# Attention stage: a root per graph, the join as one piece, and earlier copies

### What is the reference?

```python
def _layernorm(x, axis=-1, eps=1e-05):
    m = jnp.mean(x, axis=axis, keepdims=True)
    v = jnp.var(x, axis=axis, keepdims=True)
    return (x - m) / jnp.sqrt(v + eps)
...
        qkv = h @ W                                   # 4 heads of 32
        mask = jnp.where(adj == 0, -jnp.inf, 0.0)
        scores = jnp.einsum('bhid,bhjd->bhij', q, k) / np.sqrt(HEAD_DIM) + mask
        attn = jax.nn.softmax(scores, axis=-1)
        out = jnp.einsum('bhij,bhjd->bhid', attn, v)
...
    x = _layernorm(x + _L3_gnn_ref(x, L3_gnn_W, adj), axis=-1)
```

### Which lines change?

The root of each graph is taken by itself, at unit 7 of the next graph, where the roots of two graphs were taken at unit 10 of every second graph. Division, join and moments run as one piece behind unit 5 of VectorE's list, where they stood behind units 4, 5 and 6, and the joined tile is `res[:, 1]` and no longer the output tile. `leave` follows at unit 9 of every graph. ScalarE's copies of features, queries and keys move from units 7, 9, 11 to 6, 8, 10, VectorE's copy of the values from 14 to 13. The function that now takes the root was there already:

```diff
--- before.py
+++ after.py
@@ -1776,11 +1776,6 @@
                 e.wait_ge(f_pv, HEADS * (b + 1) * T + 2 * HEADS)
                 e.activation(oT, pv[:, :], ACT.Copy).then_inc(f_oc, 1)
 
-            def roots(b):
-
-                e.wait_ge(f_ve, b + 2)
-                e.activation(lve[:, :, 1, :], lve[:, :, 0, :], ACT.Sqrt).then_inc(f_sq, 2)
-
             def body(b, u, first, last):
                 for n in range(UNITS):
                     prob(b, u, n)
@@ -1788,13 +1783,13 @@
                         turned(b, n - 1)
                     if n == 2 and not first:
                         o_copy(b - 1)
-                    if n == 10 and u == 0 and not first:
-                        roots(b - 2)
-                    if n == 7 and not last:
+                    if n == 7 and not first:
+                        norm_scalar(e, f_ve, f_sq, b - 1, 0)
+                    if n == 6 and not last:
                         x_copy(b + 1)
-                    if n == 9 and not last:
+                    if n == 8 and not last:
                         q_copy(b + 1, 1 - u)
-                    if n == 11 and not last:
+                    if n == 10 and not last:
                         k_copy(b + 1, 1 - u)
 
             x_copy(0)
@@ -1802,7 +1797,7 @@
             k_copy(0, 0)
             batches(e, body)
             o_copy(B - 1)
-            roots(B - 2)
+            norm_scalar(e, f_ve, f_sq, B - 1, 0)
 
         def l3_vector(e):
             for first, k in ((f_r, TWO), (f_sc, RING), (f_pt, RING), (f_done, MORE)):
@@ -1830,7 +1825,7 @@
                 e.wait_ge(f_pv, HEADS * (b * T + n // HEADS + 1))
                 e.tensor_copy(turned_to(n), tbank[n % 2][:, :].rearrange("p (j i) -> p j i", j=T)).then_inc(f_ptc[n % 2], 1)
 
-            def divide(b, u):
+            def join(b, u):
 
                 e.wait_ge(f_p, (b + 1) * UNITS + RING)
                 e.reciprocal(rs[u], sm[u]).then_inc(f_rs, 1)
@@ -1840,34 +1835,28 @@
                                 misc[:, :].rearrange("p (a d) -> p a d", d=HD),
                                 rs[u].rearrange("p t h -> p (t h)").unsqueeze(2).to_broadcast([P, T * HEADS, HD]),
                                 ALU.mult).then_inc(f_o, 1)
-
-            def join(b, u):
-
-                e.wait_ge(f_out[u], (b - u) * (16 // 2) + MORE)
                 e.wait_ge(f_o, b + 1 + MORE)
-                e.tensor_tensor(fin[:, u, :, :], res[:, 0, :, :], xa[:, u, :, :], ALU.add).then_inc(f_r, 1)
-
-            def moments(b, u):
-
+                e.tensor_tensor(res[:, 1, :, :], res[:, 0, :, :], xa[:, u, :, :], ALU.add).then_inc(f_r, 1)
                 e.wait_ge(f_r, b + 1 + TWO)
-                st = Steps(e, f_n, b * 3 - u)
+                st = Steps(e, f_n, b * 3)
                 for t in range(T):
-                    ins_ = e.bn_stats(lbs[:, u, t, :], fin[:, u, t, :])
+                    ins_ = e.bn_stats(lbs[:, 0, t, :], res[:, 1, t, :])
                 st(ins_)
                 settle(e)
                 for t in range(T):
-                    ins_ = e.bn_aggr(lmv[:, u, t, :], lbs[:, u, t, :])
+                    ins_ = e.bn_aggr(lmv[:, 0, t, :], lbs[:, 0, t, :])
                 st(ins_)
-                e.tensor_scalar(lve[:, u, 0, :], lmv[:, u, :, 1], EPS, None, ALU.add).then_inc(f_ve, 1)
+                e.tensor_scalar(lve[:, 0, 0, :], lmv[:, 0, :, 1], EPS, None, ALU.add).then_inc(f_ve, 1)
 
             def leave(b, u):
 
-                if u == 0:
-                    e.wait_ge(f_sq, b + 2)
-                    e.reciprocal(lve[:, :, 2, :], lve[:, :, 1, :]).then_inc(f_n, 2)
-                    e.wait_ge(f_n, b * 3 + 6)
+                e.wait_ge(f_sq, b + 1)
+                e.reciprocal(lve[:, 0, 2, :], lve[:, 0, 1, :]).then_inc(f_n, 1)
+                e.wait_ge(f_n, b * 3 + 3)
+
+                e.wait_ge(f_out[u], (b - u) * (16 // 2) + MORE)
                 for t in range(T):
-                    ins_ = e.tensor_scalar(fin[:, u, t, :], fin[:, u, t, :], lmv[:, u, t, 0:1], lve[:, u, 2, t:t + 1],
+                    ins_ = e.tensor_scalar(fin[:, u, t, :], res[:, 1, t, :], lmv[:, 0, t, 0:1], lve[:, 0, 2, t:t + 1],
                                            ALU.subtract, ALU.mult)
                 ins_.then_inc(f_done, 1)
 
@@ -1878,26 +1867,17 @@
                         turned(b, n - 2)
                     if n == 1 and not first:
                         turned(b - 1, UNITS - 1)
-                    if n == 4 and not first:
-                        divide(b - 1, 1 - u)
                     if n == 5 and not first:
                         join(b - 1, 1 - u)
-                    if n == 6 and not first:
-                        moments(b - 1, 1 - u)
-                    if n == 12 and u == 0 and not first:
-                        leave(b - 2, 0)
-                    if n == 13 and u == 0 and not first:
-                        leave(b - 1, 1)
-                    if n == 14 and not last:
+                    if n == 9 and not first:
+                        leave(b - 1, 1 - u)
+                    if n == 13 and not last:
                         v_copy(b + 1, 1 - u)
 
             v_copy(0, 0)
             batches(e, body)
             turned(B - 1, UNITS - 1)
-            divide(B - 1, 1)
             join(B - 1, 1)
-            moments(B - 1, 1)
-            leave(B - 2, 0)
             leave(B - 1, 1)
 
         NW = 9
```

### What did one profiled run look like?

The page is one execution under the profiler, slowest core; times in us unless marked ns, Lnnn a source line. Parts: engine busy times, 40 slices in busy tenths (PEclk is TensorE's granted clock), DMA queues, the critical chain, the costliest instruction groups (busy, mean ns, idle before and its releaser), DMA issues. The chain is left out here.

```text
span 4740.4 us, 88929 instructions
## 1 busy us (share of the span) xinstructions
PE 3822.4 (81%) x27514; PEld 2553.0 (54%) x27514; DVE 3089.1 (65%) x12822; ACT 1244.2 (26%) x4316; POOL 1301.0 (27%) x5439
## 2 busy tenths in 40 slices
PE   6549999999999999999999998999600026778887
PEld 2238888877777766666665444454300024445554
DVE  3455555555555555657777996999999962336555
ACT  1212222222222233333332221222100000126666
POOL 0015555556666666664333000000000000000000
PEclk8869999999999999999999999999855558989988
DMA  1000000000000000000000000000000000000000
GB/s 38 22 26 2 2 2 2 2 2 2 2 2 2 2 2 2 2 2 1 1 1 1 0 0 0 0 0 0 0 0 0 0 8 4 0 2 10 7 7 14
DMA packets 29914, 20.24 MB, mean 4 GB/s; under 512 B 2672, under 2 KB 28784, under 8 KB 29552
## 3 DMA queue, kind: packets, MB, share of 16 engines
q1 hardware_dynamic: 29552, 15.80, 1.1%
HBM read 11.61 MB, written 4.19 MB: 3 GB/s over the span
## 5 line engine op out<-in xcount | busy, mean ns | idle before, releaser
L317 PE MATMUL bank<-below,ones 128*128 128x320 f32 (+2 forms) x1274 | 517.7, 488 | 0.0
L203 PEld LDWEIGHTS bank<-QX,v_col 128*128 128x128 f32 x2550 | 323.0, 189 | 302.7 <-DVE QX L521 292.4
L928 PE MATMUL bank<-junk,fm 128*128 128x512 f32 x1024 | 460.3, 592 | 0.0
L203 PE MATMUL bank<-PW 128*128 128x128 f32 (+13 forms) x2978 | 437.1, 281 | 1.2 <-DVE PW L551 0.4
L203 PE MATMUL bank<-QX,v_col 128*128 128x128 f32 x2550 | 411.8, 291 | 14.2 <-DVE QX L521 3.5
L203 PEld LDWEIGHTS bank<-PW 128*128 128x128 f32 x2978 | 381.7, 190 | 48.9 <-DVE PW L551 44.3
L203 PE MATMUL bank<-sc,ones 128*128 128x128 f32 x1532 | 330.9, 298 | 37.4 <-ACT arena L276 26.5
L2026 PE MATMUL bank<-stats,ones 128*128 128x1 f32 x2 | 0.6, 348 | 444.7 <-DVE stats L1334 444.7
L347 PE MATMUL bank<-X,arena 128*2 128x128 f32 x7392 | 320.3, 273 | 14.0 <-DVE PW L447 5.5
L928 PEld LDWEIGHTS bank<-junk,fm 128*128 128x128 f32 x1024 | 194.6, 190 | 244.9 <-issue 244.9
L495 DVE RECIPROCAL sc<-bank 128x1 f32<-128x1 f32 x372 | 62.7, 169 | 370.3 <-PE bank L203 370.3
(11 more groups left out here) (486 smaller groups left out, 8636.2 us busy)
## 6 DMA issues: line engine op xcount, KB each, us to landing
xs<-in_x SPq DMA_DIRECT2D x32, 256.0 KB, 3.0
out_dram<-arena SPq DMA_DIRECT2D x16, 256.0 KB, 2.3
adj<-in_adj SPq DMA_DIRECT2D x1, 1024.0 KB, 5.8
junk<-in_level_masks SPq DMA_DIRECT2D x1, 896.0 KB, 4.3
arena<-in_L_gnn_alpha_train SPq DMA_DIRECT2D x1, 256.0 KB, 2.7
arena<-in_L_gnn_b SPq DMA_DIRECT2D x4, 64.0 KB, 5.3
arena<-in_L_gnn_W SPq DMA_DIRECT2D x1, 192.0 KB, 2.4
w1raw<-in_L_gnn_W SPq DMA_DIRECT2D x1, 128.0 KB, 4.9
```

The costliest lines, as they stand in the source:

```text
L203: return e.matmul(o, weights, m, **kw)
L317: e.matmul(bank[7][:, 0:width], ones[:, :], below[:, 0, 0:width], start=True, stop=True)
L928: mm = e.matmul(bank[4 + k][:, :], hN[:, k, t, :], BT[:, t, :], start=False, stop=(t == T - 1))
```

### How fast was the old version?

| what | before |
|---|---|
| median of 3 runs | 4743.92 us (4742.43 to 4747.68) |
| the profiled execution | 4743.13 us, span 4740.4 us |
| busy over the span: TensorE, VectorE, ScalarE | 81%, 65%, 26% |
| attention, from 4400 to 4700 us, per 50 us stretch: TensorE, VectorE, ScalarE | 43.95 to 44.18 us, 27.87 to 30.11 us, 30.51 to 34.87 us |
| clock granted in these stretches | 0.86 to 0.97 |

### What was predicted before the run?

TensorE was taken to bound the attention stage. Roots cost 39 us, three gains save 37, the root's move 13 and the end 1: -12 us, leaned a little lower to 4729 us, between 4698 and 4757.

### What happened to the run time?

The kernel needs nearly the same time, 0.46% less.

| | before | after |
|---|---|---|
| median, same chip | 4747.68 us (4742.43 to 4752.29, 5 runs) | 4727.21 us (4722.68 to 4727.92, 5 runs) |
| ratio, 95% interval | 1 | 0.9954 [0.9941, 0.9967] |
| the profiled execution | 4743.13 us, span 4740.4 us | 4727.76 us, span 4725.9 us |

The change makes the kernel about 20 us faster (22 us by the ratio).

A forecast was written before the change was run, and what follows sets the result against it.

The forecast's parts named there:

- TensorE bounds the stage: Attention stage, last 460 us: TensorE about 88% busy, ScalarE 65%, VectorE 60%, so only TensorE's stops or slower clock count.
- Eight more roots at 4.9 us each: Attention loop: seven roots become fifteen, each at the old price of about 4.9 us, some 39 us more.
- The root is covered better at unit 7: Turn, query product and scores can run beneath the root: 4 us in place of 4.9, 13 us less over fifteen.
- The division, one unit later, removes the scores' wait of 1.5 us and about 1 us of half clock: In each graph, a later division no longer holds up the maxima: 1.5 us wait and about 1 us low clock go.
- the join in one piece loses 1 us of that: VectorE's join, run in one piece, gives back about 1 us of each graph's gains.
- The copies remove 0.7 us and much of a like wait: In each graph, the query product's 0.7 us wait for the feature copy goes, and much of one before the values.
- The three gains together: Later division and sooner copies, less the join's loss: about 2.5 us a graph, times fifteen, 37 us less.
- The end saves 1 us: At the kernel's end one leave is saved, about 1 us.
- The strongest way to the slower side: Every root stops TensorE 2 us and halves its clock, the join starves scores: about 4760 us; slower by over 0.2%: 0.20.

### Why was the forecast right in its sum, and which of its steps were wrong?

The forecast was 4729 us, 15 us below the 4743.92 us then known for the kernel before; measured were 4727.21 us, 20 us below 4747.68 us. That it came so near is in part luck: two of its steps failed, and the copies, which it had priced too low, brought what those steps did not.

**The main cause.** The 20 us are what a large gain leaves after a loss, if the parts are taken one after the other: the copies gain 45 us, the root for each graph then loses about 27 us (0.9963 of the kernel before with these two parts, 0.9906 with the copies alone), and the join then adds nothing that can be told (0.9954). The gain is that TensorE no longer stops twice in each graph to wait for ScalarE's copies: 0.74 us before the query product, and 0.74 us (0.31 us in a graph with a root) before the values. Moving the copies one unit sooner on the kernel before, and nothing else, took 45 us off (4738.8 to 4693.97 us). Only about a third of that is the idle time itself: in each graph the waits fell by 1.0 us (3.64 to 2.65), and the rest, mostly time lost to the lower clock, by 2.5 us (2.99 to 0.49), while TensorE's granted clock from 4400 to 4645 us rose from 0.91 to 0.99 of full speed. The loss shows beside both other parts as well: with these in place and the roots still taken in pairs, the kernel took 4704.05 us, against 4727.21 us with a root for each graph. The join in one piece took 13.5 us off when made alone, and made no difference that can be told on top of the copies.

**The parts don't add up.** With a root in every graph, putting the copies back (4728.44 us, 0.9969 of the kernel before) or the join back (4728.63 us, 0.9963) cost nothing that can be told against the whole change (0.9954). So with the copies late again the changed kernel kept about 15 of its 22 us: there the copies are not what the gain hangs on. The late copies brought their 1.48 us of waits back, but TensorE's stop while ScalarE loads its tables for the root shrank from 2.51 to 1.54 us, and less of the work ran at half clock (granted clock 0.98 against 0.95). The root's price depends on the copies as well. Beside the earlier copies a root for each graph cost the 27 us above; with the copies late and the join in one piece it cost nothing that can be told (0.9969 both ways). So the 45 us are the copies' worth while the roots are taken in pairs, and not what they still hold in the changed kernel. The root for each graph without either other part was not run: whether it alone would be a loss or a gain stays open.

**Point by point.**

- *TensorE bounds the stage, and its stops and clock set the time.* Right: without waits and at full clock a graph would take 25.0 us of TensorE (26.77 us less 1.77 us of waits, in a graph without a root with the copies sooner); the kernel before is 6.6 us above that and the changed one 5.7 us, 3.64 and 3.95 us of it waits, with a granted clock of 0.91 and 0.95.
- *Eight more roots at 4.9 us each, less 0.9 us for each of fifteen because the root moves under the query product: 39 - 13 = 26 us of loss.* The sum was measured, beside the other two parts, at 18 us by the ratios to 23 us by the medians (4704.05 against 4727.21). Both terms were too large. The 4.9 us came from one root late in the stage; the six graphs with a root in the trace before take 33.68, 32.83, 31.72, 34.88, 34.88 and 34.89 us, against 29.8 without, which is 4.0 us more on the mean.
- *The root is covered better at unit 7.* This step failed. TensorE stops 2.05 + 0.46 us there, against 1.95 + 0.31 us at unit 10. With copies and join as in the change, a root costs 3.2 us at unit 10 (30.6 against 27.4) and 3.4 us at unit 7 (30.69 against 27.30 with the root replaced by a copy).
- *The division, one unit later, removes the scores' wait of 1.5 us and about 1 us of half clock, and the join in one piece loses 1 us of that.* This step failed as well. The wait moved one pair of scores on, from 1.47 to 1.43 us. The half clock that I had put down to it mostly went away with the copies, though the 1.47 us stayed: from 4400 us on it followed that wait in 3 of 10 graphs with the copies alone, the weighing taking 1.08 us in the others, and in 10 of 10 before, at 1.81 to 1.94 us. With the join alone the clock came back too, but only in graphs without a root (28.4 us for 29.9), and 13.5 us in all is 0.9 us for a graph.
- *The copies remove 0.7 us and much of a like wait.* The waits were right, at 0.74 us each, or 0.31 us before the values under a root. The clock that came back with them was left out, which makes the copies 3.5 us for a graph when moved alone (31.63 to 28.14).
- *The three gains together: 2.5 us for each of fifteen graphs, 37 us.* With the roots in pairs they were 40 us (4744.27 to 4704.05). The size was right by luck: the copies alone bring all of it, and most of it had been set down to the division.
- *The end saves 1 us.* From the last copy of the output to the end of the span it is 9.0 us (4725.9 - 4716.86) where it was 11.5 (4740.4 - 4728.88): 2.5 us.
- *The strongest way to the slower side: every root stops TensorE for 2 us and halves its clock.* TensorE does stop for 2.05 us in every graph, and half clock follows; but it lasted shorter than at the late roots before, and the gains above outweighed it.

### What carries over to other kernels?

In this kernel a short stop of the engine that bounds it cost its own length and, often, the clock of the work that followed; which stops cost the clock is found by removing one at a time, as it need not be the one right in front of the slow work. A price that recurs is taken from all its instances, not from one. And a long stop in each period can take up shorter waits around it, as the root's stop shrank from 2.51 to 1.54 us here when the copies' waits came back: test a part both alone on the old kernel and undone in the new one, since the same copies were worth 45 us in the one and nothing that can be told in the other.

### What did the runs show that I had not expected?

The same wait of 1.47 us, behind the same instructions, was followed by half clock in every graph of the kernel before from 4400 us on, and in 3 of 10 graphs with nothing but the copies sooner. What differs there are the two stops for the copies in each graph. But those stops alone do not decide it: with nothing but the join in one piece, the last five graphs without a root kept the full clock with both stops of 0.74 us and the scores' wait of 1.3 to 1.4 us still in them. Why the clock falls in one case and holds in the other is not settled by these runs.

At the very end ScalarE loads the table for the square root in the shadow of other work after the change. Its timeline, first after, then before:

```profile
4717.48 1.28 ACT L655 ACT_TABLE_LOAD   x1
...
4721.38 0.20 ACT L655 ACTIVATE lve<-lve 128x4 f32<-128x4 f32 x1 [2.62 <-DVE lve L1849]
```

```profile
4733.49 1.28 ACT L1782 ACT_TABLE_LOAD   x1 [4.01 <-DVE lve L1861]
4734.78 0.21 ACT L1782 ACTIVATE lve<-lve 128x8 f32<-128x8 f32 x1
```

Before, the load itself waited for VectorE's variances; after, it is done 2.62 us before they come, and only the root waits. That takes 1.28 us off the end. The other part is the leave of one graph instead of two.
